# Maxima score tiles in twos between the convolution's taps

## The chip, the cores and the metric

One core of a Trainium2 chip runs the whole kernel. The metric is the device time of one execution in microseconds; of several executions the median is given.

## The reference

Four images of 64 x 64 positions with 128 channels go through a convolutional block with causal attention, then full attention with four heads, then a mixture of eight experts. The change concerns the first block:

```python
c1 = conv_same(jax.nn.elu(x), W1, b1)
c2 = conv_same(c1, W2, b2)                  # 3 x 3, 128 -> 256
a, b = jnp.split(c2, 2, axis=-1)
c3 = a * jax.nn.sigmoid(b)
q = f @ Wq + bq                             # f is c3 as 4096 tokens; q, k of 4, v of 16
k = f @ Wk + bk
v = f @ Wv + bv
dot = jnp.einsum('bnd,bmd->bnm', q, k) / scale
dot = dot - (1.0 - mask) * 10000000000.0    # mask: strictly lower triangle
dot = dot - jnp.max(dot, axis=-1, keepdims=True)
e = jnp.exp(dot) * mask
probs = e / (jnp.sum(e, axis=-1, keepdims=True) + 1e-10)
atten = jnp.einsum('bnm,bmd->bnd', probs, v)
...
return x + c3 + mh                          # mh: atten tiled 8 times, times W3, plus b3
```

## The kernel before

The four images are four batches, one after the other. Each engine has its own program, written out by hand, and the engines meet at semaphores only. The 4096 tokens of an image are eight chunks of 512.

In the joint stage three things run side by side for different chunks. At index j of a loop over the chunks (in the program of TensorE), chunk j's probabilities are multiplied with the values (`values0`, L1426), the scores of the next steps are made for the exponentials (`scores0`, two matmuls into two PSUM banks, L1413; ScalarE's exponential is L715), the row maxima of chunk j + 2 are found, and the second convolution of chunk j + 3 is summed.

The convolution of a chunk is 24 taps (`conv2`, L1366). A tap is one fp32 product of 256 columns, which the trace shows as two matmuls. Six taps make a quarter. After a quarter VectorE and ScalarE work on it: the first and third quarter are a copy on ScalarE (L676, L681) and two additions on VectorE (L894, L895), the second and fourth one addition (L900); behind the second comes ScalarE's tanh (L687), behind the fourth VectorE's product (L905), which ends the chunk's gating. Then TensorE projects the chunk to q, k and v (`project0`, L1346 and L1348).

The maxima of chunk c need 4(c + 1) score tiles of 128 queries by up to 512 keys (`max_tile`, L1391; one fp32r matmul each). They alternate between PSUM banks 0 and 1, so tile n waits until tile n - 2 has been reduced (semaphore `s_mu`). VectorE reduces each (L942; the tile on the diagonal with a mask, L947), and when the last is done it takes the negative maximum (L954), which becomes a row of the query table by way of `shift_row` (L1401).

The order on TensorE is fixed by a list. Each index j has 3(j + 1) points (j, d, p) between the scores and the values; `fill0` shares out taps and tiles among the points, and `taps_and_maxima` orders those of one point by a key between 0 and 1. `fill` issues them one after the other. From the same lists the program works out when VectorE does its quarters: `QUARTERS_BEFORE` says before which tile's reduction a quarter stands, one tile after the last one issued before the quarter's last tap. When ScalarE does its steps (`CONV_STEPS_AFTER`) depends on the points alone.

"Index j" in this text is that loop's index, "tile m" the m-th tile of chunk j + 2, "tap t" the t-th of chunk j + 3.

Of the kernel before, what the change touches and what calls it, by code (L numbers as in the profile page):

```python
# [132 lines left out]
def taps_and_maxima(point):  # L133

    t0, t1 = TAPS0.get(point, (0, 0))
    m0, m1 = MAXIMA0.get(point, (0, 0))
    both = [((t - t0 + 0.4) / (t1 - t0), "tap", t) for t in range(t0, t1)]
    both += [((m - m0 + 0.5) / (m1 - m0), "max", m) for m in range(m0, m1)]
    return [(kind, k) for _, kind, k in sorted(both)]


# [11 lines left out]
def maxima_before_tap(j, tap):  # L153

    points = [(j, d, p) for d in range(j + 1) for p in range(3)]
    order = [step for point in points for step in taps_and_maxima(point)]
    return sum(kind == "max" for kind, _ in order[:order.index(("tap", tap))])
# [40 lines left out]
def conv_hybrid_kernel(nc, a, consts, out):  # L198
    with ExitStack() as ctx:
# [1100 lines left out]
        def _(pe):  # L1300
# [36 lines left out]
            def batch(b, more):  # L1337
# [123 lines left out]
                def fill(j, d, p):  # L1461

                    for kind, k in taps_and_maxima((j, d, p)):
                        if kind == "tap":
                            conv2(j + AHEAD, k, k + 1)
                        else:
                            if k == 0 and j:
                                pe.wait_ge(s_t0, b * J + j)
                            max_tile(j + 2, k)
# [304 lines left out]
```

## Time and profile before

| | |
|---|---|
| median of 3 runs | 4457.59 us (4456.52 to 4459.7) |
| the profiled execution | 4457.09 us |
| its span, first to last instruction | 4455.3 us |
| TensorE busy (matmul) | 4070.0 us, 91% |
| TensorE busy (weight load) | 2032.1 us, 46% |
| VectorE busy | 3321.4 us, 75% |
| ScalarE busy | 2657.6 us, 60% |
| GpSimd busy | 469.5 us, 11% |
| mean granted clock of TensorE | 0.953 of full speed |

A row of the timeline gives the start, the length, the engine (PE is TensorE's matmul, PEld its weight load, DVE VectorE, ACT ScalarE), the line, the operation with what it writes and reads, and how many like it were merged; in brackets stands the engine's idle time before it with what ended it. Matmuls are pipelined and a record's end is modelled, so TensorE can lose time between two records that overlap: it is the distance from start to start that tells what a step takes.

### The profile page before, as it was taken

The page shows a single profiled execution, that of the slowest core. Times are in us where ns is not written, and L with a number is a line of the kernel's source. Part 1 is how long each engine was busy: PE and PEld are TensorE (multiplying, and loading weights), DVE is VectorE, ACT ScalarE, POOL GpSimd, SP SyncE. Part 2 cuts the span into 40 slices and gives each one's busy share as a digit, 9 for nine tenths or more (in the row PEclk, how much of TensorE's full clock was granted, in tenths as well). Part 3 has the DMA queues.
Part 4 walks back from the last instruction along what each step waited for, and adds up shares of the span by engine and source line. Part 5 has one row for each costly group of instructions (what it writes and reads, how often), then busy time and mean ns, then how long its engine had stood idle before and what let it go on. Part 6 is the DMA issues. An engine that isn't in the chain of part 4 may idle for free. (4 is left out here: it accounts for less than half of the span.)

```text
span 4455.3 us, 63310 instructions
## 1 busy us (share of the span) xinstructions
PE 4070.0 (91%) x21088; PEld 2032.1 (46%) x21088; DVE 3321.4 (75%) x4120; ACT 2657.6 (60%) x3325; POOL 469.5 (11%) x424
## 2 busy tenths in 40 slices
PE   6897999998899799999889969999988997999987
PEld 3663444444465344444446534444445643444434
DVE  1475899995557589999556759999945666999986
ACT  1134788883313388888232448888813244888873
POOL 2102000001410200000240020000024002000002
PEclk9899999998989999999899989999989998999998
DMA  1002000001000200000100020000010002000000
GB/s 51 1 1 51 21 15 8 15 8 36 20 1 1 64 8 15 14 10 8 36 20 1 1 64 15 8 15 8 8 35 20 1 1 64 15 8 15 15 2 19
DMA packets 75908, 80.40 MB, mean 18 GB/s; under 512 B 12816, under 2 KB 57008, under 8 KB 75568
## 3 DMA queue, kind: packets, MB, share of 16 engines
q1 hardware_dynamic: 75568, 76.07, 6.9%
q8 instruction: 189, 3.10, 0.3%
q14 instruction: 151, 1.24, 0.1%
HBM read 17.30 MB, written 8.39 MB: 6 GB/s over the span
## 5 line engine op out<-in xcount | busy, mean ns | idle before, releaser
L777 ACT ACTIVATE prob<-ps 128x1024 f32<-128x1024 f32 x2048 | 1943.6, 1033 | 355.0 <-PE ps L1557 349.8
L1149 DVE TENSOR_TENSOR psums<-psums,prob 128x2048 f32<-128x2048 f32 x704 | 1605.7, 2281 | 27.5 <-ACT prob L777 1.9
L1557 PE MATMUL ps<-qst,kst 97*128 97x512 f32 x4096 | 1201.1, 423 | 28.6 <-DMA qst<-hi 21.6
L1557 PEld LDWEIGHTS ps<-qst,kst 97*128 97x128 f32 x4096 | 705.7, 190 | 796.4 <-ACT prob L777 636.2
L1567 PE MATMUL ps<-prob,v 128*32 128x512 f32 x8192 | 1018.1, 601 | 0.0
L1145 DVE TENSOR_TENSOR psums<-prob 128x2048 f32<-128x2048 f32 x160 | 366.4, 2290 | 178.0 <-ACT prob L777 178.0
L715 ACT ACTIVATE prob<-ps 128x1024 f32<-128x1024 f32 x288 | 288.7, 1022 | 346.9 <-PE ps L1413 346.9
L1366 PE MATMUL ps<-c1v,w 128*128 128x256 f32 x1536 | 436.3, 408 | 50.2 <-SPq L494 28.5
L1567 PEld LDWEIGHTS ps<-prob,v 128*32 128x32 f32 x8192 | 198.1, 109 | 454.9 <-issue 344.4
L1366 PEld LDWEIGHTS ps<-c1v,w 128*128 128x128 f32 x1536 | 307.8, 205 | 127.7 <-issue 55.5
L942 DVE TENSOR_REDUCE mx<-ps 128x1 f32<-128x512 f32 x448 | 298.5, 689 | 82.9 <-PE ps L1391 81.4
L1391 PE MATMUL ps<-k,q 128*128 128x512 f32 (+2 forms) x576 | 288.7, 510 | 38.7 <-DVE mx L942 22.7
L1324 PE MATMUL ps<-c,w 128*128 128x512 f32 x576 | 273.3, 628 | 14.8 <-DMA w<-in_L_conv_W 7.9
L1740 PE MATMUL ps<-ew,xhT 128*128 128x512 f32 x512 | 229.1, 601 | 0.0
L1413 PE MATMUL ps<-q,k 128*128 128x512 f32 x576 | 201.6, 442 | 16.2 <-ACT prob L715 16.2
L832 ACT ACTIVATE prob<-ps,psums 128x128 f32<-128x128 f32 x512 | 145.9, 368 | 114.2 <-PE ps L1740 114.2
L512 POOL MEMSET c<- 128x66 f32 x4 | 0.6, 160 | 1818.8 <-DVE xt L1167 1818.8
L1324 PEld LDWEIGHTS ps<-c,w 128*128 128x128 f32 x576 | 112.8, 202 | 146.5 <-issue 136.4
L1577 PE MATMUL ps<-psums,ones 128*32 128x512 f32 x1280 | 167.4, 595 | 7.6 <-DVE psums L1149 7.6
L1426 PE MATMUL ps<-prob,v 128*32 128x512 f32 x1152 | 159.5, 627 | 9.6 <-POOL prob L593 9.6
L1391 PEld LDWEIGHTS ps<-k,q 128*128 128x128 f32 x576 | 107.5, 190 | 129.6 <-DVE mx L942 87.7
L621 POOL TENSOR_TENSOR prob<-prob 128x1024 f32<-128x1024 f32 x32 | 75.3, 2353 | 805.3 <-ACT prob L832 805.3
(171 smaller groups left out, 2996.3 us busy)
## 6 DMA issues: line engine op xcount, KB each, us to landing
kst<-prob SPq DMA_DIRECT2D x192, 128.0 KB, 2.4
qst<-hi SPq DMA_DIRECT2D x256, 64.0 KB, 2.0
prob<-in_x SPq DMA_DIRECT2D x16, 512.0 KB, 6.8
qst<-lo SPq DMA_DIRECT2D x128, 64.0 KB, 2.0
out<-work SPq DMA_DIRECT2D x32, 256.0 KB, 2.3
w<-in_L_conv_W SPq DMA_DIRECT2D x12, 384.0 KB, 6.2
w<-in_L_conv_W SPq DMA_DIRECT2D x4, 576.0 KB, 7.7
ew<-in_L_ffn_expert_w SPq DMA_DIRECT2D x1, 512.0 KB
```

Of the source, the lines that this page charges most:

```text
L715: act.activation(prob[:, n % RING, 0:2, :], ps[:, bank:bank + 2, :], ACT.Exp, scale=0.25).then_inc(s_e0, 1)
L777: act.activation(prob[:, kt % RING, 2 * h2:2 * h2 + 2, :], ps[:, bank:bank + 2, :], ACT.Exp, scale=float(P) ** -0.5).then_inc(s_e1, 1)
L942: ins = dve.tensor_reduce(mx[:, qt, c:c + 1], ps[:, m % 2, :], AX_X, ALU.max)
L1145: dve.tensor_tensor(group, prob[:, (kt - 1) % RING, :, :], prob[:, kt % RING, :, :], ALU.add).then_inc(s_sum, 1)
L1149: dve.tensor_tensor(group, group, prob[:, kt % RING, :, :], ALU.add).then_inc(s_sum, 1)
L1324: last = mm(ps[:, sum_bank1(j), :], w1[:, k, :], inner(c0, j, k // 3, k % 3), start=(k == 0), stop=(k == 8))
L1366: last = mm(ps[:, conv_bank(j) + q % 2, at:at + PART], w2[:, part, ky, P * half:P * half + P], c1v[:, part, r:r + ROWS, :], start=(ky == 0 ...
L1391: mm(ps[:, k % 2, 0:w], q0[:, j, P * qt:P * qt + P], k0[:, c, 0:w], start=True, stop=True).then_inc(s_ms, 1)
L1413: last = mm(ps[:, pair_bank0(n) + k, :], k0[:, kt // CT, P * (kt % CT):P * (kt % CT) + P], q0[:, j, :], start=True, stop=True)
L1557: last = mm(ps[:, bank + i, :], kst[0:97, h, P * kt:P * kt + P], qst[0:97, c % 2, h, :], start=True, stop=True)
L1567: last = mm(ps[D * h:D * h + D, 6, :], v1[:, kt, D * h:D * h + D], prob[:, kt % RING, h, :], start=(kt == 0), stop=(kt == T - 1))
L1740: last = mm(ps[:, 2 * (t % 3) + half, :], xhT[:, P * t:P * t + P], ew[:, 4 * half:4 * half + 4, :], start=True, stop=True)
```

## The change

In `taps_and_maxima` the key of a tile changes. Tiles 2i and 2i + 1 of a chunk get the same key, that of the even one plus half a step, so within a point they stand side by side.

```diff
@@ -135,7 +135,7 @@
     t0, t1 = TAPS0.get(point, (0, 0))
     m0, m1 = MAXIMA0.get(point, (0, 0))
     both = [((t - t0 + 0.4) / (t1 - t0), "tap", t) for t in range(t0, t1)]
-    both += [((m - m0 + 0.5) / (m1 - m0), "max", m) for m in range(m0, m1)]
+    both += [((m - m % 2 - m0 + 1) / (m1 - m0), "max", m) for m in range(m0, m1)]
     return [(kind, k) for _, kind, k in sorted(both)]
```

The number of taps and tiles in each point stays, and so does the order of the points. Some of the lists that follow (t a tap, M a tile):

| point | before | after |
|---|---|---|
| (0, 0, 1) | t12 t13 M4 t14 t15 t16 M5 t17 t18 t19 M6 t20 t21 t22 M7 t23 | t12 t13 t14 M4 M5 t15 t16 t17 t18 t19 t20 M6 M7 t21 t22 t23 |
| (1, 0, 2) | t10 M4 t11 M5 t12 M6 t13 M7 | t10 M4 M5 t11 t12 M6 M7 t13 |
| (2, 0, 1) | t3 M0 t4 M1 t5 M2 t6 | t3 M0 M1 t4 t5 t6 M2 |
| (2, 0, 2) | t7 M3 t8 M4 t9 M5 | M3 t7 t8 M4 M5 t9 |
| (3, 3, 0) | M19 t22 M20 t23 M21 | M19 t22 M20 M21 t23 |
| (4, 0, 1) | t2 M0 t3 M1 | t2 M0 M1 t3 |
| (4, 0, 2) | t4 M2 t5 M3 | t4 M2 M3 t5 |
| (4, 1, 2) | t10 M9 t11 M10 | M9 t10 t11 M10 |

At indices 5 and later there are no taps, and the lists stay as they are. Through the same function ten of VectorE's quarters change their place by one tile: of chunk 4 the second (from before tile 6 to before tile 7) and third (12 to 11), of chunk 5 the second (8 to 9) and third (12 to 13), of chunk 6 all four (4 to 3, 10 to 11, 16 to 15, 22 to 23), of chunk 7 the first (4 to 5) and fourth (24 to 25).

## Rows read from the trace of the kernel before

**Rows 1.** Cost groups of the page: count | busy, mean ns | idle before, releaser.
```profile
L942 DVE TENSOR_REDUCE mx<-ps 128x1 f32<-128x512 f32 x448 | 298.5, 689 | 82.9 <-PE ps L1391 81.4
L1391 PE MATMUL ps<-k,q 128*128 128x512 f32 (+2 forms) x576 | 288.7, 510 | 38.7 <-DVE mx L942 22.7
```

**Rows 2.** Busy time by stretch, second batch: about index 4, about index 5.
```profile
1384.00:1421.00 37.00, 34.20 (x165) 21.46 (x165) 27.15 (x60) 12.77 (x16) 1.71 (x4) 0.95 0.00 1
1421.00:1454.00 33.00, 30.68 (x145) 13.95 (x145) 27.92 (x61) 14.00 (x16) 1.72 (x4) 1.00 0.00 1
```

**Rows 3.** What ended TensorE's idle time before L1391: us, times.
```profile
  DVE mx L942: 110.4, 203
```

**Rows 4.** Timeline at index 3, second batch, no wait: start, length, engine, line.
```profile
1374.55 0.58 PE L1391 MATMUL ps<-k,q 128*128 128x512 f32 x1
...
1374.97 0.59 PE L1366 MATMUL ps<-c1v,w 128*128 128x256 f32 x2
...
1375.21 0.81 PE L1413 MATMUL ps<-q,k 128*128 128x512 f32 x2
...
1375.86 0.40 PE L1391 MATMUL ps<-k,q 128*128 128x512 f32 x1
...
1376.09 0.59 PE L1366 MATMUL ps<-c1v,w 128*128 128x256 f32 x2
1376.29 1.35 DVE L942 TENSOR_REDUCE mx<-ps 128x1 f32<-128x512 f32 x2 [0.43 <-PE ps L1391]
```

**Rows 5.** Timeline at the start of index 4, second batch.
```profile
1394.77 0.59 PE L1366 MATMUL ps<-c1v,w 128*128 128x256 f32 x2
...
1395.08 0.51 PE L1391 MATMUL ps<-k,q 128*128 128x512 f32 x1
...
1395.70 2.64 DVE L942 TENSOR_REDUCE mx<-ps 128x1 f32<-128x512 f32 x4
...
1396.44 0.50 PE L1391 MATMUL ps<-k,q 128*128 128x512 f32 x1
...
1396.78 0.59 PE L1366 MATMUL ps<-c1v,w 128*128 128x256 f32 x2
1397.04 0.56 PE L1391 MATMUL ps<-k,q 128*128 128x512 f32 x1
...
1398.91 1.28 DVE L942 TENSOR_REDUCE mx<-ps 128x1 f32<-128x512 f32 x2
```

**Rows 6.** TensorE's timeline at index 5, second batch, tiles without taps.
```profile
1435.44 0.73 PE L1391 MATMUL ps<-k,q 128*128 128x512 f32 x2
1436.01 0.63 PE L1413 MATMUL ps<-q,k 128*128 128x512 f32 x2
1436.73 1.10 PE L1391 MATMUL ps<-k,q 128*128 128x512 f32 x2
1437.66 0.63 PE L1413 MATMUL ps<-q,k 128*128 128x512 f32 x2
```

**Rows 7.** Timeline at the ends of indices 1 to 4, second batch: last quarter, projections.
```profile
1323.44 1.07 PE L1346 MATMUL ps<-c,wqk 128*64 128x512 f32 x2 [1.68 <-DVE c L905]
...
1354.58 1.07 PE L1346 MATMUL ps<-c,wqk 128*64 128x512 f32 x2
...
1383.13 0.68 DVE L900 TENSOR_TENSOR psums<-psums,ps 128x512 f32<-128x512 f32 x1
...
1383.93 0.69 DVE L905 SCALAR_TENSOR_TENSOR c<-psums 128x512 f32<-128x512 f32 x1
...
1384.68 0.64 PE L1346 MATMUL ps<-c,wqk 128*64 128x512 f32 x1 [0.91 <-DVE c L905]
...
1421.68 1.07 PE L1346 MATMUL ps<-c,wqk 128*64 128x512 f32 x2
```

**Rows 8.** Busy time and granted clock from chunk 6's projection on, second and third batch.
```profile
1384.60:1392.10 7.50, 7.42 (x36) 3.65 (x36) 5.12 (x17) 2.39 (x3) 0.00 (x0) 0.77 0.00 1
2481.80:2487.70 5.90, 5.84 (x36) 2.84 (x36) 5.05 (x17) 2.39 (x3) 0.00 (x0) 1.00 0.01 1
```

## The prediction

> **What bounds the kernel now.** I read the page's cost groups first, then the busy time of the joint stage by loop index, then what ended TensorE's idle time at the maxima tiles, and last the timeline of single instructions. The score tiles of the maxima (L1391, 576) and their reductions (L942, 448, and 128 masked ones at L947) [rows 1] stand in the joint stage, where index 4 of its loop keeps TensorE busy for 34.2 of 37 us and VectorE for 27.2, index 5 30.7 and 27.9 of 33 [rows 2]. So the stage goes at TensorE's pace, which walks one list in order, and what counts is each moment at which the head of that list waits. The wait in question is known: a tile may be written only when the tile two before it has been reduced, since the tiles share two banks, and 203 such waits, 110.4 us of weight-load idle, are put down to L942 [rows 3]. (That idle isn't all TensorE's: matmuls before it were still running.)
>
> **The prices, from the trace.** A tile and a tap together take 0.66 us (1374.55 to 1375.21), a tile alone 0.23 (1375.86 to 1376.09, after a score pair), so a tap 0.43 [rows 4]. A pair of scores for the exponentials takes 0.47 (0.65 from its start to the next tile, 1375.21 to 1375.86, less the half tap that still runs). The record of a tile that follows a tap begins 0.19 before its columns stream; I count from streaming. Its reduction starts 0.43 later (1375.86 to 1376.29) and takes 0.69 [rows 4]: the bank is read 1.12 us after the tile streams. Reductions that queue end 0.60 apart: two in 1.28 (1398.91) [rows 5]. Tile 2 at index 4 shows the wait: reduction 0 ends at 1395.70 + 0.69 = 1396.39, the tile's record is at 1396.44, and the next tap at 1396.78, so it streams from 1396.55, 0.16 after that end [rows 5]. A quarter of the gating on VectorE delays what stands behind it: four reductions end at 1398.34, the next starts at 1398.91 and ends at 1399.60, 1.26 later rather than 0.60, so a first or third quarter costs 0.66 [rows 5]. A fourth quarter costs 1.4: 0.80 from L900 to L905 (1383.13 to 1383.93) and 0.60 to what queues behind it [rows 7]; a second quarter is one L900, taken at the same 0.60.
>
> **The change, part by part.** No instruction is added or removed. Within each point's list two tiles now stand side by side and the taps that stood between them stand together (31 fewer separate runs of tiles in a batch, by the two lists: 107 before, 76 after). What that saves is a change of operand type: tap plus tile is 0.66 against 0.43 + 0.23 of each alone, so it saves 0 by this sum; at the tile's 512 columns at 2.4 GHz (0.213) it would be 0.015 each, 31 x 4 x 0.015 = 1.9 us. I take 0, the row of the tile alone being the nearest, and keep 1.9 for the range.
>
> What it costs is cover. Before, bank to bank takes 0.16 + 1.12 = 1.28 us for two tiles, and tile, tap, tile, tap is 1.32 of TensorE's time: the reductions just keep up. After, a pair is 0.46, and the second tile of the next pair waits for a reduction that queued behind the first: with a pair at 0 and 0.23 the reductions end at 1.12 and 1.72, so the second tile of the next pair may stream at 1.88. With two taps between pairs it is due at 0.46 + 0.86 + 0.23 = 1.55: 0.33 lost, with nothing behind it allowed to pass, neither taps nor the scores ScalarE wants. With 1.2 us of other work between the pairs (three taps, or a tap or two and scores) nothing is lost. The kernel already shows pairs without taps at index 5: two tiles take 0.93 (1436.73 to 1437.66) rather than 0.46, after a pair at 1435.44 with only scores between [rows 6].
>
> I follow the new list with these prices, by index, times from the first tap of the first point with tiles; lag is against the same event before.
> Index 4 (0 is 1394.77): tile 0 streams at 0.50, reductions 0 and 1 end at 1.62 and 2.22. Taps 3 and 4 now run before tile 2, which goes at 1.82; tile 3 is due at 2.05 and may go at 2.38, where it went before too (1397.04 + 0.11 = 2.38) [rows 5]; but tap 5, which then filled the wait, now stands behind it: lag 0.43. The first quarter of chunk 7 moves from ahead of tile 4's reduction to ahead of tile 5's: reduction 5 ends at 5.06 + 0.66 + 0.60 = 6.32, tile 7 is due at 5.78 and goes at 6.48: lag 0.87. ScalarE's wait for the tanh in the middle moves along, as the quarter it needs is behind reduction 10. Tile 21 waits 0.45: lag 1.19. The last quarter moves from ahead of tile 24 to ahead of tile 25: reduction 25 ends at 25.71 + 1.40 + 0.60 = 27.71, tile 27 goes at 27.87 rather than 26.6, and the projection of chunk 7 follows it (1421.68 before) [rows 7]: lag 1.3.
> Index 3: tiles 3, 5, 9, 16 and 21 wait 0.34, 0.57, 0.40, 0.40 and 0.40, of which the old order hid all but 0.3: lag 1.8 at the last tap. The last quarter moves behind tile 22's reduction, which can't start before its tile streams, 21.47: it ends at 22.59 and L905 at 24.0, against 1383.93 + 0.69, which is 21.51. The projection of chunk 6 waits for that (1384.68, idle 0.91 "DVE c L905") [rows 7]: lag 2.5.
> Index 2: three taps now stand ahead of tile 2, so reduction 3, behind a quarter, ends at 4.63 and tile 5 waits 1.17 (0.38 before): lag 0.9. Tile 15 waits 0.58, its bank's reduction being behind the third quarter: lag 1.4 at the projection (1354.58) [rows 7].
> Index 1: the first stretch is set by a quarter in both orders, no lag; tile 7 waits 0.34, tile 13 0.5 behind the third quarter: lag 0.75 at the last tap, for whose quarter the projection waits (1323.44, idle 1.68) [rows 7].
> Index 0: six taps between pairs, no wait: 0. Index 5 and later: unchanged lists.
> **The sum.** 0.75 + 1.4 + 2.5 + 1.3 = 5.95 us in each of four batches, 23.8. A lag isn't won back later: the indices follow each other on TensorE, and the chunk's projection, values and shift row start from the late event. To this comes the clock. From the projection of chunk 6 on, 7.5 us in the second batch run at a mean 0.77, the same work in the third takes 5.9 at 1.00 [rows 8], with idle time of 0.91 before it. The idle time before it becomes some 1.9; at chunk 4, where it is 1.68 [rows 7], the clock fell to 1.2 GHz in all four batches. If the two batches that stayed at 2.4 GHz fall too, that is 2 x 1.6 = 3.2. Together 27. The profiled execution took 4457.09 us (span 4455.3 and 1.8 around it), 0.5 below the median of 4457.59: 4457.1 + 27 = **4484**.
>
> **Rivals.** (a) *Part of the lag is absorbed.* 25 tiles stay single after the change, and at each projection TensorE waits anyway. If only the lag at the projection's own chain counts in half of the places, some 3 us a batch: 4469. Against it: these waits are on the quarter of the last tap, or on reductions behind it, and that tap is itself late. (b) *No change.* If VectorE's queue, whose sum of work is the same, sets the end of each index, the order within doesn't matter: 4457. For it: idle 1.68 and 0.91 [rows 7]. Against it: VectorE is idle for 82.9 us ahead of L942, 81.4 of them for its tiles [rows 1]. (c) *Faster.* Second tiles are issued a tap (0.43) earlier, VectorE takes them 0.60 apart rather than 0.66, and reaches the last quarter of indices 1, 2 and 3 earlier by that tap: 3 x 0.43 x 4 = 5 us, with the 1.9 above 4450; with two taps each, 4445. It decides if the banks are free when second tiles are due, that is, if 1.2 us stand between pairs; at indices 3 and 4 two taps (0.86) do. (d) *The clock falls more often.* TensorE's many small waits could lower it in the middle of an index, at 1.6 us for a fall as above [rows 8]: two or three a batch more make 13 to 19 us, 4497 to 4503. Against it: at index 5, where pairs already wait, the mean clock is 1.00 [rows 2]. The Trainium skill ("TensorE: Matmul & The Clock Gate", section "A second HAM failure mode: psum-queue depth-cycling") tells of a kernel that cycles through PSUM banks and idles so often and so briefly that its clock goes back and forth; by it (d) would come first, and index 5 of this trace doesn't agree.
>
> **How the numbers follow.** The forecast 0.62, 4470 to 4498 (0.2 us a wait either way on some 20 waits a batch, the 1.9, the clock's 0 to 6); (a) 0.12; (b) 0.10; (c) 0.06; (d) 0.10. A difference under 0.2% (8.9 us) can't be told from none here. Slower: 0.62 + 0.10 + 0.07 of (a) = 0.79; faster by over 8.9 us: 0.04 of (c); the rest, 0.17, within. For 8 in 10 the range reaches from (a)'s lower half to the lower part of (d): 4460 to 4499.
>
> **What would show it.** The projections of chunks 4, 5, 6 and 7 should start 0.75, 1.4, 2.5 and 1.3 us later counted from the finish of the index before, in all batches alike; second tiles that follow two taps should show records 0.05 after the reduction two before; the idle time put down to L942 should rise from 110.4, and VectorE's own before L942 from 82.9, while busy times stay. If the projection of chunk 6 is no later than the last tap, the moved quarter is mis-read; if the distances stay, it is (b); if they grow with the clock at 1.2 GHz within an index, it is (d).

## The result and the profile after

The changed kernel took 4477.46 us, median of 5 (4475.05 to 4488.03), the kernel before beside it 4456.52 (4449.88 to 4459.70): a ratio of 1.0057, with a 95% interval of 1.0040 to 1.0074. That is 20.9 us, or 0.57%, slower. Forecast were 4484 and slower. The profiled execution took 4475.05 us with a span of 4473.3, against 4457.09 and 4455.3 before: 18.0 us more between the two traces, which the rest of this text accounts for. The trace after is of the fastest of its five executions.

The cost groups of the page, after (count, busy, mean ns, then idle time before it and what ended it):

```profile
L942 DVE TENSOR_REDUCE mx<-ps 128x1 f32<-128x512 f32 x448 | 297.2, 688 | 115.0 <-PE ps L1391 112.8
L1391 PE MATMUL ps<-k,q 128*128 128x512 f32 (+2 forms) x576 | 256.6, 478 | 50.6 <-DVE mx L942 32.5
```

What ended TensorE's idle time before L1391, after (us, times; compare [rows 3]):

```profile
  DVE mx L942: 151.9, 255
```

The reductions are the same 448 and last the same 688 ns, but VectorE stands idle 115.0 us ahead of them rather than 82.9 [rows 1], and TensorE, its weight loads counted in, stands ahead of the tiles 255 times for one of them, 151.9 us, rather than 203 times and 110.4 [rows 3]. Neither engine has got more to do; each waits more for the other. (The tiles' own records got shorter, 478 ns from 510, without any gain: a tile's record is 0.58 us long behind a tap and 0.40 behind a matmul of its own width [rows 4], and more tiles now stand behind a tile.)

The lag is how much longer the distance from the finish of one index (L1437) to the projection of the next chunk (L1346) has become. What the clock does behind a projection, up to the next finish, lies outside this distance. At index 3, for one, it goes from 1360.49 to 1384.68 before [rows 7] and from 1361.53 to 1388.86 after (the projection after is shown further down):

```profile
1360.49 0.38 PE L1437 MATMUL ps<-w,work 128*128 128x129 f32 x1
```

```profile
1361.53 0.38 PE L1437 MATMUL ps<-w,work 128*128 128x129 f32 x1
```

Second batch, us; the rows of the lag agree in all four batches to 0.1:

| projection of chunk | 4 | 5 | 6 | 7 | sum |
|---|---|---|---|---|---|
| before | 17.77 | 21.59 | 24.18 | 29.54 | |
| after | 18.50 | 22.97 | 27.33 | 30.95 | |
| lag, measured | 0.74 | 1.38 | 3.14 | 1.42 | 6.68 |
| lag, forecast | 0.75 | 1.4 | 2.5 | 1.3 | 5.95 |

The start of index 4 in the second batch, after (start, length, engine, line, operation; compare [rows 5]):

```profile
1400.59 0.59 PE L1366 MATMUL ps<-c1v,w 128*128 128x256 f32 x2
1400.90 0.73 PE L1391 MATMUL ps<-k,q 128*128 128x512 f32 x2
1401.48 1.03 PE L1366 MATMUL ps<-c1v,w 128*128 128x256 f32 x4
1401.52 2.57 DVE L942 TENSOR_REDUCE mx<-ps 128x1 f32<-128x512 f32 x4
1402.27 1.09 PE L1391 MATMUL ps<-k,q 128*128 128x512 f32 x2
1403.20 0.59 PE L1366 MATMUL ps<-c1v,w 128*128 128x256 f32 x2
1403.44 0.81 PE L1413 MATMUL ps<-q,k 128*128 128x512 f32 x2
```

The first pair goes through, two taps follow (1401.48), and the second pair needs 0.93 us from its record to the next tap (1402.27 to 1403.20), where a pair that isn't held up needs 0.65. Tap 5, which before ran in that wait, stands behind it.

The ends of indices 1 to 4, second batch, after (compare [rows 7]):

```profile
1324.75 0.64 PE L1346 MATMUL ps<-c,wqk 128*64 128x512 f32 x1 [1.68 <-DVE c L905]
...
1386.71 0.69 DVE L942 TENSOR_REDUCE mx<-ps 128x1 f32<-128x512 f32 x1 [0.43 <-PE ps L1391]
1387.32 0.68 DVE L900 TENSOR_TENSOR psums<-psums,ps 128x512 f32<-128x512 f32 x1
1388.11 0.69 DVE L905 SCALAR_TENSOR_TENSOR c<-psums 128x512 f32<-128x512 f32 x1
1388.86 0.64 PE L1346 MATMUL ps<-c,wqk 128*64 128x512 f32 x1 [1.95 <-DVE c L905]
...
1428.49 0.50 PE L1391 MATMUL ps<-k,q 128*128 128x512 f32 x1 [0.87 <-DVE mx L942]
1428.92 0.64 PE L1346 MATMUL ps<-c,wqk 128*64 128x512 f32 x1
```

At the end of index 3 tile 22's reduction stands ahead of the last quarter and waits for its tile (idle 0.43), then the quarter runs, and TensorE waits 1.95 us for it, 0.91 before [rows 7]. At the end of index 4 tile 27 waits 0.87 for a reduction behind the moved quarter, and the projection comes after it.

### The profile page after: what moved, and what is told of

It reads as the page before. It is cut to its first block and busy times, and to the rows that moved or that the text cites. A ratio compares the mean times of both kernels' runs of the same rounds, so it can differ in the third digit from the quotient of the medians.

```text
span 4473.3 us, 63310 instructions
## 1 busy us (share of the span) xinstructions
PE 4075.6 (91%) x21088; PEld 2024.3 (45%) x21088; DVE 3318.6 (74%) x4120; ACT 2657.9 (59%) x3325; POOL 469.6 (10%) x424
## 5 line engine op out<-in xcount | busy, mean ns | idle before, releaser
L715 ACT ACTIVATE prob<-ps 128x1024 f32<-128x1024 f32 x288 | 288.7, 1022 | 349.4 <-PE ps L1413 349.2
L1366 PE MATMUL ps<-c1v,w 128*128 128x256 f32 x1536 | 410.4, 403 | 53.7 <-SPq L494 29.1
L942 DVE TENSOR_REDUCE mx<-ps 128x1 f32<-128x512 f32 x448 | 297.2, 688 | 115.0 <-PE ps L1391 112.8
L1391 PE MATMUL ps<-k,q 128*128 128x512 f32 (+2 forms) x576 | 256.6, 478 | 50.6 <-DVE mx L942 32.5
L1413 PE MATMUL ps<-q,k 128*128 128x512 f32 x576 | 202.4, 443 | 17.5 <-ACT prob L715 17.5
L1391 PEld LDWEIGHTS ps<-k,q 128*128 128x128 f32 x576 | 107.0, 190 | 160.2 <-DVE mx L942 119.5
```

The source lines that it names most:

```text
L715: act.activation(prob[:, n % RING, 0:2, :], ps[:, bank:bank + 2, :], ACT.Exp, scale=0.25).then_inc(s_e0, 1)
L942: ins = dve.tensor_reduce(mx[:, qt, c:c + 1], ps[:, m % 2, :], AX_X, ALU.max)
L1366: last = mm(ps[:, conv_bank(j) + q % 2, at:at + PART], w2[:, part, ky, P * half:P * half + P], c1v[:, part, r:r + ROWS, :], start=(ky == 0 ...
L1391: mm(ps[:, k % 2, 0:w], q0[:, j, P * qt:P * qt + P], k0[:, c, 0:w], start=True, stop=True).then_inc(s_ms, 1)
```

## The experiments

The change does two things through one function: it **orders** TensorE's list, and, as `maxima_before_tap` reads the same list, it **moves ten quarters** of VectorE by a tile. The theory has two parts to match: the pairs wait for banks that a queued reduction still holds, and the moved quarters sit behind reductions which the new order makes late. The rivals are the clock, and that the tiles' and taps' order is harmless and the quarters do it all (or the reverse). Lags below are of the second batch, for the projections of chunks 4, 5, 6 and 7, against the kernel before unless said otherwise.

**order_only: the pairs in TensorE's list, the quarters where they were.**

```diff
-def taps_and_maxima(point):
+def taps_and_maxima(point, paired=True):
...
-    order = [step for point in points for step in taps_and_maxima(point)]
+    order = [step for point in points for step in taps_and_maxima(point, False)]
```

> TensorE's list is the changed one, VectorE's quarters stand before the same tiles as in the kernel before. Theory (second tiles wait for their bank, and the moved quarters lengthen some of these waits): the prices of the prediction, followed again with the old places, give lags of 0.25, 0.8, 1.1 and 0.7 us at the projections of chunks 4 to 7, counted from the finish of the index before, against 0.74, 1.38, 3.14 and 1.42 measured for the whole change; 2.9 us a batch, some 11 us in all, the clock aside. Rival 1, the quarters alone are the cause: no lag at any of the four, time as before. Rival 2, only the order of tiles counts: lags as with the whole change, 6.7 us a batch.

Measured: 4467.00 us (median of 10, 4440.31 to 4476.12) against 4457.67 of before (14), ratio 1.0017 (1.0000 to 1.0034). Lags 0.18, 0.88, 0.93, 0.93: 2.9 a batch of the change's 6.7. So the order alone has a lag in each batch, less than half of the whole; in time the interval of its ratio reaches down to none.

**quarters_only: TensorE's list as before, the quarters where the change puts them.** The same edit with the two arguments exchanged (single in the list, paired in `maxima_before_tap`).

> TensorE's list is that of the kernel before, VectorE's ten quarters stand where the change puts them. Theory: a quarter that is put behind a reduction comes a reduction later, one that is put ahead of it holds a bank 0.66 us longer; index 1 about 0, index 2 0.3, index 3 some 1.0 (the last quarter of chunk 6 behind tile 22), index 4 0.6 us: 2 us a batch, 8 us in all. Rival 1 (quarters alone): 6.7 us a batch, 27 us. Rival 2 (order alone): 0.

Measured: 4473.83 us (median of 5), ratio 1.0043 (1.0028 to 1.0058). Lags -0.16, 0.14, 1.44, 0.61: 2.0. The end of index 3 (line numbers of this kernel are 3 higher):

```profile
1380.21 0.69 DVE L945 TENSOR_REDUCE mx<-ps 128x1 f32<-128x512 f32 x1
1380.82 0.68 DVE L903 TENSOR_TENSOR psums<-psums,ps 128x512 f32<-128x512 f32 x1
1381.62 0.69 DVE L908 SCALAR_TENSOR_TENSOR c<-psums 128x512 f32<-128x512 f32 x1
1382.37 0.64 PE L1349 MATMUL ps<-c,wqk 128*64 128x512 f32 x1 [1.60 <-DVE c L908]
```

The last quarter (L903, L908) is queued behind a reduction and the projection waits 1.60 us for it, without any pair in the list: this is the quarter's place alone. 2.9 + 2.0 is 4.9 of 6.7. The other 1.8 exist only where both are there. At index 1 this is seen at a single tile: tile 13, whose bank's reduction stands behind the third quarter, loses 0.52 us in the changed kernel and nothing in order_only or here. For the rest the reading is argued and not shown: a quarter's 0.66 or 1.4 us delays the reductions behind it, and in the paired order the next tile is due sooner. The timed difference of this kernel is larger than that of order_only although its lag is smaller. The traces point to the clock: work from a projection to the finish behind it runs longer at the low clock here (at chunk 5, in three of four batches, 8.9 to 10.5 us for what takes 5.91 at 2.4 GHz throughout), and order_only's trace has next to none of that. That trace is order_only's fastest execution, 4440.31, at a mean granted clock of 0.959; over all executions the mean is 0.952 to 0.959 there and 0.950 to 0.953 here. That part isn't the lag, and it is taken up below.

**q63_back: the change, with the last quarter of chunk 6 back ahead of tile 22.**

```diff
+QUARTERS_BEFORE[(5, 22)] = QUARTERS_BEFORE.pop((5, 23))
```

> The changed kernel with one quarter put back: the last quarter of chunk 6 stands before tile 22's reduction again, not before tile 23's; TensorE's list is the changed one. Theory: the quarter starts behind reduction 21 rather than 22, 1.1 us earlier, and the projection of chunk 6, which waits for it, too: its distance from the finish of the index before falls from 27.32 to 26.2 us; the other three indices stay. Rival (only TensorE's order counts): 27.3.

Measured: 4472.15 us in one execution, before 4447.18 on that chip; one time on each side can't carry a verdict. The distance to chunk 6's projection fell from 27.33 to 26.20, those of chunks 4, 5 and 7 stayed within 0.2 (18.51, 22.96, 31.12). The end of index 3:

```profile
1380.29 0.68 DVE L900 TENSOR_TENSOR psums<-psums,ps 128x512 f32<-128x512 f32 x1
1381.09 0.69 DVE L905 SCALAR_TENSOR_TENSOR c<-psums 128x512 f32<-128x512 f32 x1
1381.70 0.68 DVE L942 TENSOR_REDUCE mx<-ps 128x1 f32<-128x512 f32 x1
1381.84 1.07 PE L1346 MATMUL ps<-c,wqk 128*64 128x512 f32 x2 [0.83 <-DVE c L905]
```

The quarter now runs ahead of the reduction, and TensorE's wait is 0.83 rather than 1.95. One tile's place of one quarter is worth 1.13 us. But 26.20 less 24.18 leaves 2.0, though the quarter is back.

**q61_63_back: also chunk 6's second quarter back, from behind tile 10's reduction to ahead of it.**

```diff
+QUARTERS_BEFORE[(5, 22)] = QUARTERS_BEFORE.pop((5, 23))
+QUARTERS_BEFORE[(5, 10)] = QUARTERS_BEFORE.pop((5, 11))
```

> As the run before, and the second quarter of chunk 6 also stands before tile 10's reduction again, not before tile 11's. ScalarE's tanh waits for it, and the exponentials stand behind the tanh: in the changed kernel the scores after it waited 0.62 us more than in the kernel before, which the prediction left out. Theory: that goes too, 25.5 us from finish to projection at index 3. Rival (that wait has another cause): 26.2, as in the run before.

Measured: 4465.40 us (one execution), chunk 6 at 25.65, the others unchanged (18.50, 22.98, 30.97). Here is what that second quarter did. In the changed kernel, at index 3:

```profile
1375.60 0.68 DVE L900 TENSOR_TENSOR psums<-psums,ps 128x512 f32<-128x512 f32 x1
1376.31 0.72 ACT L687 ACTIVATE psums<-psums,b2h 128x512 f32<-128x512 f32 x1 [4.09 <-DVE psums L900]
1376.94 1.01 ACT L715 ACTIVATE prob<-ps 128x1024 f32<-128x1024 f32 x1
1377.13 0.59 PE L1366 MATMUL ps<-c1v,w 128*128 128x256 f32 x2
...
1378.00 0.73 PE L1413 MATMUL ps<-q,k 128*128 128x512 f32 x2 [0.27 <-ACT prob L715]
```

and with the quarter back:

```profile
1364.72 0.68 DVE L900 TENSOR_TENSOR psums<-psums,ps 128x512 f32<-128x512 f32 x1
1365.43 0.72 ACT L687 ACTIVATE psums<-psums,b2h 128x512 f32<-128x512 f32 x1 [1.80 <-DVE psums L900]
1367.49 1.02 ACT L715 ACTIVATE prob<-ps 128x1024 f32<-128x1024 f32 x1 [1.33 <-PE ps L1413]
1368.54 0.59 PE L1366 MATMUL ps<-c1v,w 128*128 128x256 f32 x2
1368.78 0.81 PE L1413 MATMUL ps<-q,k 128*128 128x512 f32 x2
```

In the first, ScalarE's tanh (L687) has stood waiting 4.09 us for the quarter; the exponential behind it (L715) starts late, and the scores that reuse its bank (L1413) start 0.87 us after the tap's record rather than the 0.24 of two rows with no wait between them (1374.97 to 1375.21 in [rows 4]). In the second, ScalarE waits for TensorE instead (1.33 <-PE), the exponential is early, and the scores follow the tap by 0.24. This is a wait that reaches from VectorE through ScalarE to TensorE, and the forecast had no term for it.

**half_before and half_after: the unmasked tiles' reductions read 256 of the 512 columns,** in the order of before and in that of the change.

```diff
-                                ins = dve.tensor_reduce(mx[:, qt, c:c + 1], ps[:, m % 2, :], AX_X, ALU.max)
+                                ins = dve.tensor_reduce(mx[:, qt, c:c + 1], ps[:, m % 2, 0:CH // 2], AX_X, ALU.max)
```

> The kernel before, but the unmasked reductions read only the first 256 of the 512 columns of a tile (so the maxima of these tiles are over half of the keys); tiles, order and waits stay. A reduction should take about 0.36 us rather than 0.69. This is the base for the run beside it. Theory: waits at tiles nearly vanish, the projections of chunks 5 to 7 come 1 to 2 us earlier each: 4430 to 4445 us. Rival (TensorE isn't held by the reductions at all): as before.

> The changed kernel with the same cut: reductions of unmasked tiles read 256 of 512 columns. Theory (bank waits): with reductions of 0.36 us the second tile of the next pair may stream about 1.2 us after the first of this one, against 1.55 when it is due behind two taps, so the lags against the other cut kernel shrink from 0.74, 1.38, 3.14 and 1.42 us to 0 to 0.3 each, except where a moved quarter decides (index 3, up to 0.8): less than 1.5 us a batch, under 6 us in all. Rival (pairs cost TensorE as such, by their order, by operand changes or by the clock): the same 5 to 7 us a batch, 20 us or more.

Measured: 4412.99 us (median of 4), ratio 0.9898 (0.9880 to 0.9915) to before; 4421.44 (4), ratio 0.9915 (0.9896 to 0.9934). The page's group of the reductions, first of half_before, then of half_after:

```profile
L942 DVE TENSOR_REDUCE mx<-ps 128x1 f32<-128x256 f32 x448 | 184.3, 423 | 139.2 <-PE ps L1391 137.2
```

```profile
L942 DVE TENSOR_REDUCE mx<-ps 128x1 f32<-128x256 f32 x448 | 179.8, 422 | 172.4 <-PE ps L1391 170.8
```

A reduction takes 0.42 us rather than 0.69, and the order of before gains by it too: its distances are 17.37, 20.79, 23.67 and 28.41, each 0.4 to 1.1 shorter, and its waits for L942 fall from 203 and 110.4 us to 108 and 59.0. So even the single order paid for its banks. The time fell further than the 4430 to 4445 expected: the expectation counted neither index 5, where tiles stand without taps in either order and whose finish comes 3.9 us a batch earlier, nor the clock, by which the work behind the four projections is 11 us shorter in the four batches. What the change adds to that is 0.34, 0.60, 1.78 and 0.76 here, 3.5 a batch, against 6.7 with whole reductions: half of its price goes with the length of the reduction. A second tile that follows two taps now mostly goes through: of the 20 pairs with just two taps ahead of them 16 were held up in the changed kernel, and 4 are here (tiles 4 and 5 of index 2, in each batch). TensorE's rows of half_after, third batch, index 3 (tiles 0 and 1, two taps, tiles 2 and 3, a tap):

```profile
2441.76 0.81 PE L1391 MATMUL ps<-k,q 128*128 128x512 f32 x2
2442.41 1.03 PE L1366 MATMUL ps<-c1v,w 128*128 128x256 f32 x4
2443.09 0.81 PE L1391 MATMUL ps<-k,q 128*128 128x512 f32 x2
2443.74 0.59 PE L1366 MATMUL ps<-c1v,w 128*128 128x256 f32 x2
```

The second pair takes 0.65 less the 0.19 of the tap ahead of it that still streams, 0.46. But under 1.5 was expected, and 3.5 is more than twice that: the expectation counted the banks and allowed for a moved quarter at index 3 only, but the quarters stand where they were moved to at every index, whatever a reduction takes.

**half_order_only: the short reductions, with the order of order_only.**

> The changed list on TensorE, the quarters where the kernel before has them, and reductions of unmasked tiles over 256 of 512 columns. With both cut kernels known (lag of the changed one 0.36, 0.60, 1.79 and 0.76 us at chunks 4 to 7), this tells what of the rest is the moved quarters. Theory: with reductions of 0.42 us pairs behind two taps don't wait, only those behind one; 0 to 0.3 at each index, under 1 us a batch. Rival (pairs cost TensorE as such): the order keeps its 0.2, 0.9, 0.9 and 0.9 us of the uncut kernel.

Measured: 4412.04 us (one execution); distances 17.36, 21.39, 23.97 and 28.55, that is 0.0, 0.60, 0.30 and 0.14 more than half_before. 1.0 in all, where under 1 was expected (at chunk 5 0.60 rather than 0.3 at most), of the 3.5 of half_after: the other 2.5 need the moved quarters. With the bank held 0.27 us less, the order costs 1.0 a batch rather than 2.9 in this one execution.

**fours: four tiles side by side.**

```diff
-    both += [((m - m % 2 - m0 + 1) / (m1 - m0), "max", m) for m in range(m0, m1)]
+    both += [((m - m % 4 - m0 + 2) / (m1 - m0), "max", m) for m in range(m0, m1)]
```

> Tiles in groups of four (the key of the first of four), the quarters following by the same function. Theory: the third and fourth tile of a group wait for the first two, 0.8 and 0.4 us in a full group with nothing behind them allowed to pass, so the lags grow over those of pairs: 8 to 14 us a batch at the four projections together, against 6.7 with pairs. Rival (grouping saves operand changes, and something else makes pairs slow): no more than with pairs.

Measured: 4562.2 us in one execution, 115 more than before on that chip. Lags 5.9, 3.0, 3.1 and 3.4, 15.4 a batch, more than the 8 to 14 expected; and index 0, where pairs had no wait, takes 8.0 us a batch longer from its first tile to its projection, which the expectation left out. Index 3, second batch:

```profile
1404.11 0.81 PE L1391 MATMUL ps<-k,q 128*128 128x512 f32 x2
1404.73 2.57 DVE L942 TENSOR_REDUCE mx<-ps 128x1 f32<-128x512 f32 x4 [0.82 <-PE ps L1391]
1405.48 1.09 PE L1391 MATMUL ps<-k,q 128*128 128x512 f32 x2 [0.56 <-DVE mx L942]
1406.41 1.02 PE L1366 MATMUL ps<-c1v,w 128*128 128x256 f32 x4
```

What ended TensorE's idle time before the tiles (us, times):

```profile
  DVE mx L942: 242.6, 344
```

Two go through, the third waits until the first has been reduced, and four take 2.3 us to the next tap (1404.11 to 1406.41) where four tiles without a wait would take 1.11 (4 x 0.23, and the 0.19 of the tap ahead). Runs of four cost more than runs of two, and 344 waits are the number to set beside 203 and 255.

**ahead7 and ahead6: single tiles as before, with the taps over 0.7 and 0.6 of an index's points rather than 0.8,** to see whether another place of the cover is better.

```diff
-        ahead = points[:max(1, round(0.8 * len(points)))]
+        ahead = points[:max(1, round(0.7 * len(points)))]
```

> The kernel before (tiles one at a time), the taps shared out over the first 0.7 of an index's points rather than 0.8. The runs so far say that what TensorE waits for at an index's end is the last quarter of the taps or reductions queued behind it; with the taps done a point or two earlier that quarter is out of the way, but the last tiles stand without taps between them, each pair 0.8 us longer than its work. Theory: 0.3 to 0.5 us less at each projection, 1 to 2 us a batch, 4450 us or little more than nothing. Rival (the tiles without cover cost more than the quarter): 1 to 2 us a batch more, 4463 us.

> The same with 0.6. Theory: the same quarter is out of the way already at 0.7, and more tiles stand without taps: as 0.7 or 1 us a batch worse. Rival (the earlier the taps, the better): a further 1 us a batch less.

Measured: 4477.87 us (4), ratio 1.0056 (1.0039 to 1.0073); 4465.39 (10), ratio 1.0023 (1.0013 to 1.0034). Both slower, where ahead7 was expected to be faster and ahead6 to be the worse of the two: the joint stage's first to last event takes 237 to 244 us a batch in ahead7 and 239.5 to 240.1 in ahead6, against 233.9 to 241.3 before. Over the four batches the lags are 8.3 us in ahead7 and 5.2 in ahead6, at chunks 5 and 6. The tiles at the end of an index then have no taps at all beside them; whether that is the cause wasn't tested. The two aren't in the order of their shares, so this is no slope to read a best value from. None of the kernels that compute the whole beat the one before.

## Why the prediction was right, and where it was not

**The bound.** Right. TensorE has the same instructions and is busy for 33.85 us of 37 about index 4, compare [rows 2]; what was added is waiting at the head of its list.

**The prices.** A pair is 0.46, as taken, and the saving at a change of operand type is nothing, as taken. At index 0, where nothing waits, after:

```profile
1282.69 0.81 PE L1391 MATMUL ps<-k,q 128*128 128x512 f32 x2
1283.34 1.03 PE L1366 MATMUL ps<-c1v,w 128*128 128x256 f32 x4
```

0.65 from the pair's record to the next tap, less 0.19 of the tap ahead, is 0.46, twice the 0.23 of a tile alone [rows 4]. The 1.9 us that the range kept for this term is out.

**Index 1, 2 and 4.** Lags 0.74, 1.38 and 1.42 against 0.75, 1.4 and 1.3. The single waits, counted from a pair's record to the next step less the 0.65 of a pair without a wait, are near the forecast or shorter: at index 1 tile 13 loses 0.52 (forecast 0.5), at index 2 tile 5 0.95 (1.17) and tile 15 0.51 (0.58), at index 4 tile 21 0.39 (0.45). Tile 7 of index 4 loses 0.40 rather than 0.70, though the lag behind it is 0.87 as forecast; some of that comes earlier, 0.1 at a wait of the scores for ScalarE.

**Index 3** is the term that was mis-sized: 3.14 against 2.5. The tile waits are near those of the forecast (0.32, 0.45, 0.38, 0.38 and 0.39 at tiles 3, 5, 9, 16 and 21, against 0.34, 0.57 and three times 0.40), and the end is set, as forecast, by a last quarter that stands behind tile 22's reduction. What was left out is the tanh: the forecast noted for index 4 that ScalarE's wait moves along with the second quarter, and gave it no price at either index. At index 3 it delays the scores, and tile 22 behind them, by 26.20 - 25.65 = 0.55, as q61_63_back shows. The lag at the record of tile 22, before the last quarter comes into it, says the rest: it is 2.45 in the changed kernel and 1.89 with both quarters back. So the pairs' waits make 1.89 (forecast 1.8), the tanh some 0.55, and the last quarter the 0.69 from 2.45 to 3.14 (forecast 0.7). The missing term is the tanh, and it is nearly all of the difference. It belongs to the quarters: quarters_only has the same wait there (0.87 us from the tap's record to the scores), order_only has none (0.24).

With the last quarter in its old place the lag even falls, from 1.89 at tile 22 to 1.47 at the projection: tile 21 now stands ahead of the last tap and not behind it, so its reduction, which the quarter follows, ends sooner behind that tap. That is the gain of a tap that rival (c) named, 0.42; moving the quarter gives it away.

**What causes the lag.** Of 6.7 a batch the order alone makes 2.9, the quarters alone 2.0, and 1.8 need both. Reductions of half the columns take 3.2 off the 6.7. The forecast counted pairs and quarters in one list and so had their product in it; it didn't tell them apart.

**The clock.** In the traces this term came out with the wrong sign. Forecast was +3.2, as the two batches that stayed at 2.4 GHz behind chunk 6's projection would fall too. The distance from the projection to the finish behind it, by batch, us:

| projection of chunk | before | after | change |
|---|---|---|---|
| 4 | 9.55, 9.55, 7.90, 7.90 | 6.35, 6.35, 6.35, 6.35 | -9.5 |
| 5 | 9.11, 5.91, 5.91, 5.91 | 7.47, 7.46, 5.91, 5.91 | -0.1 |
| 6 | 7.49, 7.47, 5.91, 5.91 | 9.11, 9.11, 5.91, 5.91 | +3.3 |
| 7 | 5.03, 5.03, 5.03, 5.03 | 6.65, 6.65, 5.03, 5.04 | +3.2 |

In stretches, busy time of each engine and granted clock: chunk 4's projection of the second batch before, then after the same, then behind chunk 6's in the second and the third batch (compare [rows 8]):

```profile
1323.44:1332.99 9.55, 9.55 (x38) 5.17 (x38) 4.43 (x15) 2.39 (x3) 0.00 (x0) 0.64 0.00 0
```

```profile
1324.70:1331.10 6.40, 6.35 (x39) 3.23 (x39) 4.43 (x15) 2.40 (x3) 0.00 (x0) 1.00 0.00 0
1388.80:1398.00 9.20, 9.14 (x37) 4.80 (x37) 4.50 (x16) 2.40 (x3) 0.00 (x0) 0.63 0.00 1
2492.80:2498.80 6.00, 5.92 (x37) 2.85 (x37) 4.47 (x16) 2.40 (x3) 0.00 (x0) 1.00 0.01 1
```

Behind chunk 6 nearly the same amount, 3.3, comes by another way than forecast: the two batches that fell before stay low for longer, and the two that stayed at 2.4 GHz still do, with TensorE idle 1.95 us ahead of them in place of 0.91. Behind chunk 7 another 3.2 were not forecast; there tile 27 has waited 0.87 us ahead of the projection. Behind chunk 4 the fall to 1.2 GHz is gone in all four batches, which gives back 9.5, although the idle time before it is 1.59 to 1.68 us in both kernels. In sum -3.1. So idle time just before a projection doesn't settle whether the clock falls behind it; the forecast assumed that it does. What does isn't known from these runs: order_only has the 6.35 at chunk 4 in three batches of four, quarters_only mostly 7.9. It also differs between executions of one kernel: the five of the changed kernel had mean granted clocks from 0.956 (the traced one, 4475.05 us) to 0.952 (4488.03). So the -3.1 is that of one execution on each side and not of the change.

**The account.** The lags of the four batches 26.9; the clock behind the four projections -3.1; the rest of the joint stage -2.7; outside it -3.1. Together 18.0, the difference of the spans. The rest of the joint stage is nearly all the clock again, at places that the forecast didn't look at: behind chunk 3's projection the way to the finish is 3.7 us shorter in the four batches (mean granted clock 0.55 to 0.64 before; 0.62, 1.00, 0.63 and 0.81 after), from the first tile to that projection it is 1.6 shorter (in the second batch, where most of it lies, at 0.91 rather than 0.79), and the last finish is 2.7 longer, as it runs at 1.2 GHz in three batches after and in none before. What is outside the stage isn't traced. The forecast had 27 as 23.8 of lag and 3.2 of clock: the lag was 3 too small, the clock behind the projections 6 too large. That 27 came as near to the 20.9 of the medians as it did is in part luck, as two misses of opposite sign met. The lag is the part that repeats: at a mean granted clock of 0.952 the changed kernel took 4488.03, and the kernel before, in seven executions beside order_only with that same mean, 4458.60 to 4465.71, which is 22 to 29 less.

**The rivals.** (a), that the lag is absorbed at the projections, fell: the lags arrive whole. (b) fell with it. (c), that second tiles go earlier and VectorE gains by it, fell at the condition that it named itself: only index 0, with six taps between pairs, meets the 1.2 us everywhere, and with short reductions, where two taps are enough, the change still isn't faster (half_after's median is 8.45 us above half_before's). Its gain at the last quarter is there, as index 3 shows, but the moved quarter takes it away. (d), that the many small waits lower the clock in the middle of an index, isn't what happened. About index 4 and about index 5, after, then the same without the head of each stretch:

```profile
1391.50:1428.50 37.00, 33.85 (x157) 20.75 (x156) 24.76 (x56) 12.31 (x14) 1.72 (x4) 0.93 0.01 1
1428.50:1464.00 35.50, 33.30 (x153) 15.20 (x157) 28.26 (x61) 14.43 (x16) 1.72 (x4) 0.95 0.00 1
1397.00:1428.50 31.50, 28.35 (x139) 17.94 (x138) 21.77 (x44) 10.69 (x12) 1.72 (x4) 1.00 0.01 1
1434.50:1464.00 29.50, 27.30 (x129) 12.44 (x132) 24.49 (x54) 13.06 (x14) 1.72 (x4) 1.00 0.00 1
```

The granted clock, 0.93 and 0.95 against 0.95 and 1.00 [rows 2], carries the fall behind the projection at the head of each stretch; behind that head it is 1.00 to the end, through all the waits at tiles. Over the whole span it is 0.956 against 0.953. What the Trainium skill tells of a kernel whose clock goes back and forth as it cycles through PSUM banks ("TensorE: Matmul & The Clock Gate", section "A second HAM failure mode: psum-queue depth-cycling") isn't seen in this trace: there are 52 more waits on banks, and the mean clock is no lower.

## What to carry to other kernels

Where two banks are handed back and forth between an engine that walks its list in order and one that empties them, work that needs no bank belongs between the tiles, one piece behind each: two tiles side by side win nothing and need the whole round of the bank (here 0.43 + 0.69 + 0.16 = 1.28 us for two tiles) in other work before the next two. If an order is used for two things, here TensorE's list and the places of VectorE's quarters, cost the second user apart: here 2.0 of 6.7 us came from it alone and 1.8 more from both together. For each moved step follow its readers one engine further than the wait you know of, since the tanh on ScalarE was the term that was missing.

## What the runs showed of the hardware that was not expected

In the two traces the clock behind chunk 4's projection fell to 1.2 GHz four times of four before and none of four after, with the same idle time of 1.6 to 1.7 us ahead of it, and behind the 1.95 us ahead of chunk 6's it fell in two batches and not in the two others. A reduction of 256 columns took 0.42 us where 512 take 0.69, so half of the columns save 0.27 and not half; 0.36 was expected.
